# Expert tiles begin at step 30 instead of 16, with rewritten steps and beginning

### What does this kernel compute?

```python
x = x + attention(layernorm(x), ctx, ctx, w_proj, b_proj)   # x, ctx: (32, 128, 256) f32
# attention: softmax(q k^T / sqrt(16)) v for each head, then out @ w_proj.T + b_proj
xf = layernorm(x).reshape(4096, 256)
idx = argmax(xf @ Wr.T + br)                                # one of 8 experts for each token
y = relu(xf @ W1[idx].T + b1[idx]) @ W2[idx].T + b2[idx]    # 256 -> 1024 -> 256
x = x + y.reshape(32, 128, 256)
```

### What does the change do?

LEAD goes from 16 to 30. The loads of constants move from ScalarE's queue to SyncE's, among the first loads of x and of the keys, which are now issued ahead of the steps. The constants are split in two loads. The bias of the projection is no longer split into three bf16 parts and added by a matmul: GpSimd adds it to the copy of x that the residual add reads. VectorE's residual add stands further back in its step, and while the pipeline fills (negative steps) the first layer norm's statistics stand behind the row maxima. Up to step 28 the turns of q go to another PSUM bank. ScalarE runs one exponential, and TensorE 56 small matmuls, before their first work. The expert's number is read by TensorE at the start of the step.

```diff
...
-LEAD = 16
+LEAD = 30
 PICK_AHEAD = 3
...
         CONSTS_IN = 16 * 5
-        CONSTS_SET = 9
+        CONSTS_SET = 4
+        MASKS_SET = 2
+        FIRST_CONSTS = CONST_WIDTH - P
+        WARM_UP = 56
         NUMBERS = 9
...
         def _(sp):
+            def load_x(b):
+
+                sp.dma_start(x_sb[b % 4][:, :], x_rows[b * P:b * P + P, :]).then_inc(x_in[b % 4], 16)
+
+            def load_k(b):
+
+                sp.dma_start(k_t[b % 4][:, :, :].rearrange("p g s -> p (g s)"),
+                             ctx_heads[b * P:b * P + P, :]).then_inc(k_in[b % 4], 16)
+
+            load_x(0)
+            sp.dma_start(cst[:, 0:FIRST_CONSTS], consts[:, 0:FIRST_CONSTS]).then_inc(cst_in, 16)
+            load_x(1)
+            load_k(0)
+            load_x(2)
+            load_k(1)
+            load_x(3)
+            sp.dma_start(b_proj_sb[:, :], spread(b_proj, 0, P)).then_inc(consts_in, 16)
+            load_k(2)
+            sp.dma_start(w_proj_sb[:, :, :], w_proj_t.rearrange("(c p) n -> p c n", p=P)).then_inc(consts_in, 16)
+            sp.dma_start(cst[:, FIRST_CONSTS:CONST_WIDTH], consts[:, FIRST_CONSTS:CONST_WIDTH]).then_inc(mask_in, 16)
+            sp.dma_start(wr_sb[:, :, :], wr_t.rearrange("(c p) n -> p c n", p=P)).then_inc(consts_in, 16)
+            sp.dma_start(b_r_sb[:, :], spread(b_r, 0, P)).then_inc(consts_in, 16)
+            sp.dma_start(b1_sb[:, :, :], b1_cols).then_inc(consts_in, 16)
+            load_k(3)
+
             def step(s):
...
                     sp.dma_start(t_in[i % 4][:, :], routed[bass.ds(first, P), :]).then_inc(t_loaded[i % 4], 16)
-                if s.has(-7):
+                if s.has(-7, 4):
                     b = s.item(-7)
-                    if b >= 4:
-                        sp.wait_ge(norm1, b - 3)
-                    sp.dma_start(x_sb[b % 4][:, :], x_rows[b * P:b * P + P, :]).then_inc(x_in[b % 4], 16)
-                    if b == 0:
-                        sp.dma_start(cst[:, :], consts).then_inc(cst_in, 16)
-                if s.has(-3):
+                    sp.wait_ge(norm1, b - 3)
+                    load_x(b)
+                if s.has(-3, 4):
                     b = s.item(-3)
-                    if b >= 4:
-                        sp.wait_ge(shifted_done, b - 3)
-                    sp.dma_start(k_t[b % 4][:, :, :].rearrange("p g s -> p (g s)"),
-                                 ctx_heads[b * P:b * P + P, :]).then_inc(k_in[b % 4], 16)
+                    sp.wait_ge(shifted_done, b - 3)
+                    load_k(b)
                 if s.has(0):
...
                 if s.number == 2:
-                    sp.wait_ge(consts_set, CONSTS_SET)
+                    sp.wait_ge(pad_set, 1)
                     sp.dma_start(routed[SPARE:SPARE + P, :], pad[:, :]).then_inc(spare_written, 16)
...
             pool.wait_ge(number_set, 5)
-            pool.memset(pad[:, D:D + 1], NOWHERE).then_inc(consts_set, 1)
+            pool.memset(pad[:, D:D + 1], NOWHERE).then_inc(pad_set, 1)
             for p in range(4):
...
                     pool.tensor_tensor(rs1[b % 2][:, :], ve1[b % 2][:, :], const("power"), ALU.pow).then_inc(root1, 1)
+                if s.has(1):
+                    b = s.item(1)
+                    if b == 0:
+                        pool.wait_ge(consts_in, CONSTS_IN)
+                    pool.wait_ge(xr_in[b % 2], 16 * (b // 2 + 1))
+                    pool.tensor_tensor(xr_sb[b % 2][:, :], xr_sb[b % 2][:, :], b_proj_sb[:, :], ALU.add).then_inc(xr_ready, 1)
                 if s.has(5):
...
         def _(act):
-            act.dma_start(b_proj_sb[:, :], spread(b_proj, 0, P)).then_inc(consts_in, 16)
-            act.dma_start(w_proj_sb[:, :, :], w_proj_t.rearrange("(c p) n -> p c n", p=P)).then_inc(consts_in, 16)
-            act.dma_start(wr_sb[:, :, :], wr_t.rearrange("(c p) n -> p c n", p=P)).then_inc(consts_in, 16)
-            act.dma_start(b_r_sb[:, :], spread(b_r, 0, P)).then_inc(consts_in, 16)
-            act.dma_start(b1_sb[:, :, :], b1_cols).then_inc(consts_in, 16)
+            act.wait_ge(warm_set, 1)
+            act.activation(warm[:, :], warm[:, :], ACT.Exp)
             act.wait_ge(cst_in, 16)
...
                     act.wait_ge(q_turned, b + 1)
-                    act.activation(q_t[b % 4][:, :, :], bank_m[:, :].rearrange("p (g t) -> p g t", t=P), ACT.Copy).then_inc(q_read, 1)
+                    src = bank_y if s.number < LEAD - 1 else bank_m
+                    act.activation(q_t[b % 4][:, :, :], src[:, :].rearrange("p (g t) -> p g t", t=P), ACT.Copy).then_inc(q_read, 1)
                 if s.has(3):
...
         def _(pe):
+            pe.wait_ge(warm_set, 2)
+            for _ in range(WARM_UP):
+                pe.matmul(bank_y[:, 0:P], ones_bf[:, :], ones_bf[:, :], start=True, stop=True)
             pe.wait_ge(cst_in, 16)
-            pe.wait_ge(consts_in, CONSTS_IN)
             pe.wait_ge(consts_set, CONSTS_SET)
...
             def step(s):
+                if s.has_tile(1):
+                    e = pe.value_load(tile_expert[0:1, s.tile(1):s.tile(1) + 1], min_val=0, max_val=E - 1)
                 if s.has(1):
...
                         pe.wait_ge(t_turned_read, i + 2)
-                    e = pe.value_load(tile_expert[0:1, i:i + 1], min_val=0, max_val=E - 1)
                     second_layer(i, 0, e)
...
                     b = s.item(2)
+                    if b == 0:
+                        pe.wait_ge(consts_in, CONSTS_IN)
+                        pe.wait_ge(masks_set, MASKS_SET)
                     pe.wait_ge(o_read, b + 1)
...
                         pe.wait_ge(logits_read, s.item(4) + 1)
-                    else:
-                        pe.wait_ge(q_read, s.item(-2) + 1)
-                    pe.matmul(bank_m[:, 0:D], ones_bf[:, :], b_proj_parts[:, :], start=True, stop=False)
                     for c in range(KC):
-                        last = pe.matmul(bank_m[:, 0:D], o_t[:, c, :], w_proj_sb[:, c, :], start=False, stop=(c == KC - 1))
+                        last = pe.matmul(bank_m[:, 0:D], o_t[:, c, :], w_proj_sb[:, c, :], start=(c == 0), stop=(c == KC - 1))
                     last.then_inc(proj_done, 1)
...
                     pe.wait_ge(norm1, b + 1)
-                    if s.has(2):
+                    if s.number < LEAD - 1:
+                        bank = bank_y
+                        if s.has(4):
+                            pe.wait_ge(n_read, s.item(4) + 1)
+                        elif s.has(-2):
+                            pe.wait_ge(q_read, s.item(-2) + 1)
+                    else:
+                        bank = bank_m
                         pe.wait_ge(x2_done, s.item(2) + 1)
-                    elif s.has(-2):
-                        pe.wait_ge(q_read, s.item(-2) + 1)
                     parts = q_pad[b % 2][:, :, :, :].rearrange("p g j d -> p g (j d)")
-                    turn(bank_m, 0, [parts[:, g, :] for g in range(PER)]).then_inc(q_turned, 1)
+                    turn(bank, 0, [parts[:, g, :] for g in range(PER)]).then_inc(q_turned, 1)
                 if s.has_tile(1):
...
                         bank = bank_y
+                        pe.wait_ge(q_read, s.item(-3) + 1)
                     else:
...
         def _(dve):
+            dve.memset(warm[:, :], 0.0).then_inc(warm_set, 1)
+            dve.memset(ones_bf[:, :], 1.0).then_inc(warm_set, 1)
+            for p in range(2):
+                dve.memset(q_pad[p][:, :, :, DH:ROWS], 0.0).then_inc(consts_set, 1)
+            dve.memset(smax[:, :, :], 0.0).then_inc(consts_set, 1)
+            dve.memset(bank_v[:, :], 0.0).then_inc(consts_set, 1)
+
             def prepare():
-                for p in range(2):
-                    dve.memset(q_pad[p][:, :, :, DH:ROWS], 0.0).then_inc(consts_set, 1)
-                dve.memset(smax[:, :, :], 0.0).then_inc(consts_set, 1)
-                dve.memset(bank_v[:, :], 0.0).then_inc(consts_set, 1)
-                dve.memset(ones_bf[:, :], 1.0).then_inc(consts_set, 1)
+                dve.wait_ge(mask_in, 16)
                 dve.wait_ge(cst_in, 16)
-                dve.tensor_copy(before[:, :], const("before")).then_inc(consts_set, 1)
-                dve.tensor_copy(taken[:, :], const("taken_first")).then_inc(consts_set, 1)
+                dve.tensor_copy(before[:, :], const("before")).then_inc(masks_set, 1)
+                dve.tensor_copy(taken[:, :], const("taken_first")).then_inc(masks_set, 1)
                 dve.tensor_copy(given[:, :], const("given_first")).then_inc(pick, 1)
...
-                split, rest, kept = sem("split"), o_sb[:, :, :].rearrange("p h d -> p (h d)"), xr_sb[1][:, :]
-                dve.tensor_copy(b_proj_parts[:, :], b_proj_sb[:, :]).then_inc(split, 1)
-                dve.wait_ge(split, 1)
-                dve.tensor_tensor(rest, b_proj_sb[:, :], b_proj_parts[:, :], ALU.subtract).then_inc(split, 1)
-                dve.tensor_scalar(kept, b_proj_parts[:, :], const("part0"), None, ALU.mult).then_inc(split, 1)
-                dve.wait_ge(split, 3)
```

(59 more changed lines are left out.)

### What did one profiled run look like?

How to read it: one execution, slowest core, us unless ns; L and a number is a source line. 1 busy time by engine, 2 the same in 40 slices (tenths; PEclk the granted TensorE clock), 3 DMA queues, 4 the chain that set the end, 5 groups by cost and what they waited for, 6 DMA issues and landing times. The chain is left out here.

```text
span 556.9 us, 16280 instructions
## 1 busy us (share of the span) xinstructions
PE 505.0 (91%) x5791; PEld 443.4 (80%) x5791; DVE 289.9 (52%) x1392; ACT 249.9 (45%) x576; POOL 130.1 (23%) x245
## 2 busy tenths in 40 slices
PE   0668999998899999999999999898999999999993
PEld 0557777776788888888888888788999999999992
DVE  5557888787755555555554555343444443444210
ACT  2256666666545544554444444433423333333330
POOL 3102333333222222222222222222221111111011
PEclk9999999999999999999999999999999999999997
DMA  3465566659724444444444433333656655455500
GB/s 108 143 182 172 177 193 193 212 182 303 247 97 145 156 154 154 155 154 155 144 144 147 145 126 127 125 116 107 208 185 214 206 187 187 179 172 181 178 1 0
DMA packets 38015, 88.54 MB, mean 159 GB/s; under 512 B 5678, under 2 KB 24625, under 8 KB 32817
## 3 DMA queue, kind: packets, MB, share of 16 engines
q1 hardware_dynamic: 32976, 77.85, 43.4%
q0 software_dynamic: 3408, 8.66, 4.2%
q10 hardware_dynamic: 1552, 1.00, 0.6%
HBM read 77.58 MB, written 10.82 MB: 159 GB/s over the span
## 5 line engine op out<-in xcount | busy, mean ns | idle before, releaser
L476 PE MATMUL second<-w_sb,hid 128*128 x624 | 149.3, 382 | 11.2 <-issue 9.5
L476 PEld LDWEIGHTS second<-w_sb,hid 128*128 128x128 f32 x624 | 112.5, 190 | 24.8 <-issue 12.7
L389 ACT ACTIVATE hid<-hidden,b_now 128x128 f32<-128x128 f32 x220 | 62.7, 368 | 108.7 <-PE hidden L466 105.1
L466 PE MATMUL hidden<-t_nt,w_now 128*128 128x128 f32 x880 | 107.2, 275 | 0.0
L466 PEld LDWEIGHTS hidden<-t_nt,w_now 128*128 128x128 f32 x880 | 104.3, 192 | 1.1
L408 ACT ACTIVATE p_t<-scores 128x2048 f32<-128x2048 f32 x32 | 60.1, 1880 | 55.4 <-PE scores L458 55.4
L350 POOL DMA_INDIRECT out<-t_out,t_id x39 | 39.5, 1013 | 180.2 <-DVE t_id L819 180.2
L823 DVE TENSOR_REDUCE smax<-scores 128x16 f32<-128x2048 f32 x32 | 73.1, 2286 | 8.8 <-PE scores L458 8.2
L364 POOL DMA_INDIRECT routed<-row,spot_i x32 | 32.9, 1028 | 101.4 <-DVE spot_i L711 101.4
L730 DVE TENSOR_TENSOR row<-mixed,xr_sb 128x256 f32<-128x256 f32 x32 | 13.6, 424 | 81.4 <-PE mixed L546 81.4
L389 ACT ACTIVATE hid<-scores,b_now 128x128 f32<-128x128 f32 x92 | 26.2, 367 | 48.5 <-PE scores L466 47.4
(11 more groups left out here) (109 smaller groups left out, 658.2 us busy)
## 6 DMA issues: line engine op xcount, KB each, us to landing
w_now<-in_w_rows SPq DMA_DIRECT2D x39, 1024.0 KB, 5.4
k_t<-in_ctx_heads SPq DMA_DIRECT2D x32, 256.0 KB, 3.1
w_sb<-in_w_chunks SPq DMA_DIRECT2D x16, 512.0 KB, 4.8
t_in<-routed SPq DMA_DIRECT2D x39, 136.0 KB, 2.2
v_one<-in_ctx_rows SPq DMA_DIRECT2D x32, 136.0 KB, 3.1
x_sb<-in_x SPq DMA_DIRECT2D x32, 128.0 KB, 2.1
xr_sb<-in_x SPq DMA_DIRECT2D x32, 128.0 KB, 3.4
b_sb<-in_b SPq DMA_DIRECT2D x1, 1024.0 KB, 8.5
```

The costliest lines, as they stand in the source:

```text
L389: act.activation(hid[i % 2][:, n, :], src[:, c, :], ACT.Relu, bias=b1_now[i % 2][:, n:n + 1]).then_inc(hid_read, 1)
L466: last = pe.matmul(bank[:, c, :], w1_now[i % 3][:, k, f:f + P], t_nt[i % 2][:, k, :], start=(k == 0), stop=(k == KC - 1))
L476: last = pe.matmul(bank_y[:, 0:D], hid[i % 2][:, n, :], w2, start=(n == 0), stop=(n == FC - 1))
```

### How long did it take before?

| what | value |
|---|---|
| time, median of 3 runs | 560.57 us (559.4 to 561.68) |
| profiled execution, time | 558.71 us |
| profiled execution, span | 556.9 us |
| TensorE (PE) busy | 505.0 us, 91% |
| its weight loads (PEld) | 443.4 us, 80% |
| VectorE (DVE) busy | 289.9 us, 52% |
| ScalarE (ACT) busy | 249.9 us, 45% |
| GpSimd (POOL) busy | 130.1 us, 23% |
| granted TensorE clock, mean | 0.994 |

### Did it help?

The edit saved 3.3% of the run time.

The changed kernel takes 542.77 us (541.38 to 543.42, 4 runs) against 561.12 us for the kernel before on the same chip: a ratio of 0.9674 with a 95% interval of [0.9643, 0.9705], so 3.3% faster. The span of the profiled execution went from 556.9 to 541.6 us. These two executions differ by 15.3 us, the medians by 18.3: the profiled execution of before (558.71 us) was faster than all four that were timed beside the changed kernel, that of the changed kernel (543.42 us) was the slowest of its four.

The account below looks back on a forecast made before the run. The prediction took the tensor engine to bound nearly everything. Terms of 5 us for splitting mixed steps, 4.4 us for steps already alone and 5 us at the beginning summed to -14.4 us: likeliest 546 us, range 540 to 553.

Parts of the forecast that it names:

- Fourteen mixed steps exchanged for fourteen of each kind save 5 us: Middle of the kernel: 14 mixed steps become 14 of attention alone and 14 tiles alone, 14 x (6.9 + 7.17 - 14.43) = -5 us.
- the 15 attention steps that were alone already: Steps without tiles in the kernel before: each was to get 0.29 us shorter, 4.4 us in all.
- The attention step at 6.9 us: A step of attention alone was put at 6.9 us after the change, an estimate, against 7.19 us before.
- the loop of projection, residual add, row maximum and scores: Attention alone: a loop of tensor and vector engine limits it; the vector engine waits 1.19 us for the projection.
- The bias matmul's removal and the freed turns of q: Attention step: bias matmul taken out, transposes of q starting without the residual add; both counted in the 6.9 us estimate.
- The beginning at 5 us: Start of the kernel: without bias split and table load, with keys loaded early, the first exponential comes 5 us before 27.3 us.
- the first scores waited for their keys until 14.78 us: Start of the kernel before: late keys held the first scores until 14.78 us; one reason for the 5 us.
- The warm-up "may add a little": Start of the kernel: the warm-up matmuls may add a little to the 5 us saved; no size given.
- The way to a slower kernel, the bias add on GpSimd in the loop: Attention steps: GpSimd's bias add or the moved residual add delays the loop, 7.71 us a step, 570 us; slower 0.05.
- ScalarE's table load, which the forecast counted in the beginning: Start of the kernel before: q was ready at 9.66 us behind a table load; its removal is part of the 5 us.

### Why was the prediction right, and for which wrong reason?

The forecast was 546 us, 14.4 us faster, with a range of 540 to 553. The medians moved by 18.3 us to 542.77, in the range. The main cause of the gain is the rewriting of the steps and of the beginning, not the later start of the tiles. With the rewriting and tiles from step 16 on, as before, the kernel took 537.43 us against 559.38, 3.98% faster; starting the tiles at step 30 in that kernel gives part of this back (542.77 us, 3.26% faster), and starting them at step 30 in the old kernel gave nothing (561.75 us, 0.37% slower, ratio 1.0037, [1.0013, 1.0061]). Between the old and the rewritten kernel with tiles from step 30 in both, the profiled spans differ by 559.4 - 541.6 = 17.8 us: 7.3 at the first exponential, 6.6 over the next 29 attention steps, 3.9 behind them, which were not taken apart.

- **Fourteen mixed steps exchanged for fourteen of each kind save 5 us: near as a sum, wrong as a saving of the later tiles.** The forecast set 6.9 us for a new attention step and 7.17 us for a tile alone against the old mixed step of 14.43 us, so it compared new code with old code. The rewritten mixed step takes 13.69 us on average and 13.81 in the middle of its stage, with TensorE busy in 40.00 of 40 us; apart, the two cost 6.92 + 7.24 = 14.16 us. Splitting 14 of them costs 14 x 0.35 = 4.9 us, and measured some 4 to 5 us. The tile alone was also put too low: its outputs come every 7.24 us, which makes the term -4.1 us and not -5.
- **What the forecast overlooked: the wait before the second layer.** TensorE stood 16 times, 9.5 us in all, ahead of the expert's second layer, by "issue", that is for no other engine. It read the expert's number from memory right there. With tiles from step 16, reading it at the start of the step instead took the kernel from 547.62 to 537.43 us, and the mixed step from 14.41 to 13.69 us. Splitting the steps removes most of these waits too (with the late start of the tiles alone 2 of the 16 were left), so the forecast's term holds a gain that the early read gives without any splitting. By the profiled spans, 15.3 us less 8.1 at the start and 15 x (7.19 - 6.98) = 3.2 (averages with picks) for the 15 attention steps that were alone already leave 4.0 us for the term of 5. That it came out near is partly luck: the forecast knew neither the wait nor what the splitting costs once the wait is gone.
- **The attention step at 6.9 us: right.** It measured 6.92 us without picks, 7.13 before. The reason holds: the step goes with the place of VectorE's residual add in the loop of projection, residual add, row maximum and scores. With only that add back at its old place the step was 7.11 us and the kernel took 550.48 us, though the bias matmul stayed out. The bias matmul's removal and the freed turns of q, named beside it, don't show without the moved add. The average with the first step and the picks was 6.98 us, 2 us more over 29 steps than the forecast.
- **The beginning at 5 us: right in kind, too small.** It gave 8.1 us at the first exponential (27.3 to 19.2 us). The mis-sized part is the loads: x itself arrived earlier, the statistics of its layer norm starting at 2.85 instead of 5.03 us, because the loads of weights and biases no longer run beside it from ScalarE's queue. With those five loads back on that queue the statistics started at 4.90 and the first exponential at 23.9 instead of 19.2 us. The trace shows this share of the start, the time doesn't: that kernel took 544.78 us, against 542.73 for the one without warm-up on the same chip, with overlapping intervals. One reason that the forecast gave, that the first scores waited for their keys until 14.78 us, the trace of before doesn't show: TensorE ran the second turn of q right up to them.

```profile
13.76 1.09 PE L450 MATMUL mixed<-cst,q_pad 128*128 128x128 f32 x4 [1.66 <-ACT q_t L418]
...
14.78 2.09 PE L458 MATMUL scores<-k_t,q_t 32*128 32x128 f32 x32
```

- **The warm-up "may add a little": nothing in the time.** Without it the first exponential came 2.1 us later, but the time was 542.73 against 542.77 us. With it the first two turns of q took 0.61 and 0.63 us, but the third, behind a wait of 2.58 us for VectorE, 1.06 again.
- **The way to a slower kernel, the bias add on GpSimd in the loop: it did not happen.** The add took 0.73 us in the profile, and VectorE's residual add waited for the projection alone, 1.06 us in a step without picks:

```profile
L770 DVE TENSOR_TENSOR row<-mixed,xr_sb 128x256 f32<-128x256 f32 x32 | 13.6, 424 | 38.0 <-PE mixed L578 38.0
```

ScalarE's table load, which the forecast counted in the beginning, took 1.28 us in both traces: before at 7.76 us, ahead of the first work on q, after at 0.74 us, while the loads run. The Trainium skill, "ScalarE: Activation LUTs", section "What ACT_TABLE_LOAD costs", gives some 1283 ns for the load itself; the traces agree.

### What carries over to other kernels?

Price a change of schedule with the steps that the new code will have: when one diff speeds up the steps and also rearranges them, the old step time on one side of the sum gives the gain to the wrong part. Look for waits by "issue" on the engine that bounds a stage; a register read right ahead of an operation with a run-time address cost 0.7 us a step here; read at the start of the step it left one wait of 1.0 us in the whole kernel. Where two kinds of work together keep TensorE busy throughout, taking them apart gains nothing: here it cost 0.35 us a step.

### What did the runs show of the hardware?

The granted clock of TensorE fell in the middle of the kernel, where the tiles set in. In the changed kernel TensorE had been busy 37.93 of the 40 us from 180 to 220 us. At 225 us it stood 1.29 us, waiting for VectorE, and between 226 and 230 us the granted clock was 0.57, near the lower of its two levels (0.50, that is 1.2 GHz; 1.00 is 2.4 GHz):

```profile
226.28 0.42 PE L481 MATMUL hidden<-cst,o_sb 128*128 128x128 f32 x2 [1.29 <-DVE q_t L836]
...
227.06 1.91 PE L535 MATMUL weighed<-p_t,v_one 128*17 128x128 f32 x32
...
226.00:230.00 4.00, 3.72 (x46) 2.73 (x46) 2.33 (x2) 1.73 (x4) 0.73 (x1) 0.57 0.89 276
```

The 32 matmuls of the weighed values took 1.91 us where they take 1.07 at 1.00. The step lasted 10.56 us (221.51 to 232.07), against 8.20 in the kernel without warm-up, whose clock stayed at 1.00 over the same wait of 1.29 us. The fall needs neither the warm-up nor the late start of the tiles: the kernel before with tiles from step 30 and nothing else, which has no warm-up, had 0.79 at the same point (240 to 248 us), the changed kernel with tiles from step 16 had 0.52 (135 to 140 us), and the kernel before kept 1.00. What decides it stays open. The Trainium skill, "TensorE: Matmul & The Clock Gate", section "Part 1: The HAM clock gate", says that there are two levels, 1.2 and 2.4 GHz, and that recent activity of the engine decides between them; the matmul times, nearly doubled, agree, and the execution that kept its clock over the same wait shows that the wait alone doesn't decide it.

At the very start the profile's clock and the matmuls disagree: in the kernel before the clock reads 1.00 from 11 to 28 us, while the first turn of q took 1.09 us and the scores 2.09 us, nearly twice their later 0.60 and 1.17. In the changed kernel it reads 0.51 in 12 to 15 us, where the turn took 1.06 us and the scores 2.01. Rows of the kernel before and of the changed one:

```profile
14.00:17.00 3.00, 2.87 (x36) 2.25 (x35) 0.33 (x3) 1.19 (x3) 1.08 (x4) 1.00 0.80 248
...
12.00:15.00 3.00, 3.00 (x37) 2.59 (x37) 1.36 (x4) 1.20 (x2) 0.81 (x2) 0.51 0.89 251
```

So at the start of the kernel before the durations are read here, not the clock.
